# Moving the third output block's residual add from ScalarE and GpSimd to VectorE

**Trace summary.** The page is one execution under the profiler, slowest core; times in us unless marked ns, Lnnn a source line. Parts: engine busy times, 40 slices in busy tenths (PEclk is TensorE's granted clock), DMA queues, the critical chain, the costliest instruction groups (busy, mean ns, idle before and its releaser), DMA issues. The chain is left out here.

```text
span 3761.5 us, 50919 instructions
## 1 busy us (share of the span) xinstructions
PE 3479.3 (92%) x18272; PEld 3031.2 (81%) x18272; DVE 3157.4 (84%) x4807; ACT 1660.9 (44%) x2837; POOL 2017.1 (54%) x1298
## 2 busy tenths in 40 slices
PE   5998999889998899989999899998999989999899
PEld 4986779767897778977789677996779967699677
DVE  7987989879798797987989778898788977898877
ACT  2332744237432474424734256332564326543165
POOL 2543755437454475544745547455465545654455
PEclk9999999999999999999999999999999999999999
DMA  5214322143311332123321233212332133321323
GB/s 211 68 42 152 110 101 68 57 146 113 107 60 61 132 126 93 59 79 123 127 92 60 84 124 121 93 51 101 110 118 93 51 115 108 114 87 57 127 101 110
DMA packets 186283, 371.52 MB, mean 99 GB/s; under 512 B 7946, under 2 KB 9010, under 8 KB 185778
## 3 DMA queue, kind: packets, MB, share of 16 engines
q1 hardware_dynamic: 186034, 368.26, 28.6%
HBM read 267.56 MB, written 100.66 MB: 98 GB/s over the span
## 5 line engine op out<-in xcount | busy, mean ns | idle before, releaser
L441 POOL TENSOR_TENSOR t<-t 128x768 f32<-128x768 f32 x256 | 532.7, 2081 | 529.8 <-DVE t L813 529.8
L1092 PE MATMUL bank<-w_hi,x_hi 128*128 128x384 f32 x2322 | 784.0, 338 | 4.0 <-ACT x_hi L557 4.0
L434 POOL TENSOR_TENSOR x_lo<-xa,x_hi 128x512 fp32r<-128x512 f32 x363 | 498.0, 1388 | 540.1 <-ACT x_hi L557 540.1
L1093 PE MATMUL bank<-w_lo,x_hi 128*128 128x384 f32 x2322 | 785.1, 338 | 0.0
L970 DVE SCALAR_TENSOR_TENSOR bank<-big,wdw,bank 128x512 f32<-128x512 f32 x1072 | 747.8, 745 | 20.2 <-PE bank L1260 17.3
L562 ACT ACTIVATE t<-t 128x768 f32<-128x768 f32 x256 | 217.5, 850 | 869.9 <-POOL t L441 869.9
L502 POOL TENSOR_TENSOR prod<-prod 128x512 f32<-128x512 f32 x320 | 412.4, 1289 | 250.0 <-ACT prod L651 231.3
L823 DVE SCALAR_TENSOR_TENSOR kt<-t 128x384 f32<-128x384 f32 x256 | 545.0, 2129 | 0.0
L1097 PE MATMUL bank<-w_hi,x_lo 128*128 128x384 f32 x2322 | 536.5, 339 | 0.5 <-POOL x_lo L434 0.5
L1092 PEld LDWEIGHTS bank<-w_hi,x_hi 128*128 128x128 f32 x2322 | 437.3, 188 | 5.1 <-ACT x_hi L557 4.4
L1093 PEld LDWEIGHTS bank<-w_lo,x_hi 128*128 128x128 f32 x2322 | 436.5, 188 | 0.0
(11 more groups left out here) (131 smaller groups left out, 7078.8 us busy)
## 6 DMA issues: line engine op xcount, KB each, us to landing
xr<-x SPq DMA_DIRECT2D x128, 768.0 KB, 4.6
xa<-x SPq DMA_DIRECT2D x66, 768.0 KB, 6.2
x_scratch<-xr SPq DMA_DIRECT2D x64, 768.0 KB, 3.5
xa<-x_scratch SPq DMA_DIRECT2D x64, 768.0 KB, 6.1
xr<-x_scratch SPq DMA_DIRECT2D x64, 768.0 KB, 4.8
out<-xr SPq DMA_DIRECT2D x64, 768.0 KB, 3.5
big<-x SPq DMA_DIRECT2D x8, 768.0 KB, 10.1
w_raw<-wqkv_t SPq DMA_DIRECT2D x1, 1728.0 KB, 6.9
```

The costliest lines, as they stand in the source:

```text
L434: nc.gpsimd.tensor_tensor(dst, src, hi, ALU.subtract).then_inc(s_lo, 1)
L441: nc.gpsimd.tensor_tensor(a, a, b[:, :, ::-1, :], ALU.add).then_inc(s_add, 1)
L1092: nc.tensor.matmul(dst, hi(k), whi(k), start=first and k == 0, stop=False)
L1093: nc.tensor.matmul(dst, hi(k), wlo(k), start=False, stop=False)
```

**Timings so far.**

- time, median of 3 runs: 3766.07 us (3763.28 to 3771.29)
- profiled execution: 3763.28 us, span 3761.5 us
- PE (matmul) busy: 3479.3 us, 92%
- DVE (VectorE) busy: 3157.4 us, 84%
- POOL (GpSimd) busy: 2017.1 us, 54%
- ACT (ScalarE) busy: 1660.9 us, 44%
- granted TensorE clock, mean: 0.985

**Reference program.**

```python
x = x + _L0_conv_ref(_gn(x), Wq, bq, Wk, bk, Wv, bv, Wfc, bfc)   # linear attention, 6 heads, rotary q and k
x = x + _L1_conv_ref(_gn(x), fft_filter, w_in, w_dw, w_out)

def _L1_conv_ref(x, fft_filter, w_in, w_dw, w_out):
    t = jnp.einsum('bchw,oc->bohw', x, w_in)
    tp = t.reshape(b, hid, hb, P, wb, P)                          # 8 x 8 patches
    tf = jnp.fft.rfft2(tp, axes=(3, 5)) * fft_filter[None, :, None, :, None, :]
    t = jnp.fft.irfft2(tf, s=(P, P), axes=(3, 5)).reshape(b, hid, h, w)
    t = depthwise_3x3(t, w_dw)
    x1, x2 = (t[:, :hid // 2], t[:, hid // 2:])
    g = jax.nn.gelu(x1, approximate=False) * x2
    return jnp.einsum('bchw,oc->bohw', g, w_out)
```

**Modification.** The copy on ScalarE and the add on GpSimd are gone, with the semaphore between them and the wait that guarded `vt` at the start of an image. VectorE adds block 2 of chunk c-3 itself, in step c, behind its first three taps of chunk c-2.

```diff
-NPROJ = NCH - 1
...
-        proj_c = vt[:, :, :, 0:P].rearrange("p a k n -> p (a k) n")[:, 0:TPC, :]
...
-        s_proj = sem("s_proj")
...
-                def add_residual(c, loads, par):
-
-                    gp.wait_ge(s_xr[par], loads * 16)
-                    gp.wait_ge(s_proj, i * NPROJ + c + 1)
-                    mine = xr[:, par, 2].rearrange("p (a n) -> p a n", a=TPC)
-                    nc.gpsimd.tensor_tensor(mine, mine, proj_c, ALU.add).then_inc(s_res, 1)
-
...
                     if within(edge, 0, NCH, -1):
-                        for q in range(1, 3):
-                            add_product(c - 1, q)
-                    if 3 <= c <= NCH + 1:
-                        add_residual(c - 3, i * 12 + 7 + h + par, 1 - par)
-                    if within(edge, 0, NCH, -1):
-                        for q in range(3, POOL_TAPS - 1):
+                        for q in range(1, POOL_TAPS - 1):
                             add_product(c - 1, q)
...
-                if i > 0:
-                    act.wait_ge(s_res, (i * 16 - 2) * 3 + 9)
                 tile_a(i * NT, 0)
...
-                    if 3 <= c <= NCH + 1:
-                        act.wait_ge(s_out, (i * 16 + c - 3 + NCH) * 3 + 9)
-                        act.wait_ge(s_res, (i * 16 + c - 3 + NCH) * 3 + 6)
-                        nc.scalar.activation(proj_c, bank[OUTB][:, :].rearrange("p (a n) -> p a n", a=TPC), ACT.Copy)\
-                            .then_inc(s_proj, 1)
...
                         tap(c - 2, 6, 2, last)
                         tap(c - 2, 6, 0, last)
                         tap(c - 2, 7, 2, last)
+                    if within(edge, 0, NCH, -3):
+                        add_out(3, 2)
                     if gated:
                         tap(c - 2, 7, 0, last)
                         tap(c - 2, 8, 2, last)
```

**After the run.** The kernel now needs 0.93% more time.

| | before | after |
|---|---|---|
| time, median of 4 runs each | 3767.27 us (3763.28 to 3771.29) | 3801.27 us (3799.98 to 3806.09) |
| profiled execution | 3763.28 us, span 3761.5 us | 3797.91 us, span 3795.8 us |
| DVE busy | 3157.4 us | 3188.5 us |
| ACT busy | 1660.9 us | 1627.6 us |
| POOL busy | 2017.1 us | 1954.3 us |

The ratio is 1.0093 (95% interval 1.0076 to 1.011): about 34 us slower. The forecast was 3795 us, with a range of 3783 to 3805 us.

What follows compares the result with a forecast made beforehand. In an image's last stage VectorE's own work and a fixed 0.52 us round trip to TensorE were taken to set the 18.03 us step; 6 x 0.61 x 8 images = 29.3 us, so 3766 + 29 = 3795 us, range 3783 to 3805 us.

Steps and rivals of the forecast that it cites:

- the copy on ScalarE and the add on GpSimd are beside the path: In an image's last stage, where VectorE sets the pace, removing ScalarE's copy and GpSimd's add was taken as off the path.
- an add costs VectorE 0.61 us: Third residual add on VectorE, timed from its start to that of the next instruction: 0.61 us.
- the add is free in the last step but one of an image and paid in the last: VectorE idles 9.91 us behind the steady steps, TensorE late with projection: free; then TensorE waits 1.60 us for gated values: paid.
- paid in full in five steady steps: Five of the third add's seven runs an image lie in steady steps, each costing the full 0.61 us.
- The forecast 3.66 us an image: Added time in an image's last stage: six paid adds of 0.61 us, out of seven.
- a fixed round trip of 0.52 us to TensorE: VectorE idles 0.52 us before the second residual add: TensorE's next output block waits until the first add has read the PSUM bank.
- the 1.03 us: VectorE's tap reading the products, others about 0.7 us; GpSimd's relief might save 0.3 us, in the strongest not-slower case.
- the add costs the same anywhere on VectorE outside the round trip: The third add, placed outside the round trip when its block is ready, hides nothing and waits for nothing: 0.61 us.
- the forecast 29.3 us: Whole added time: 6 paid adds x 0.61 us x 8 images, in the images' last stages.

**Why the prediction was right in time and wrong in the loop.**

The main cause of the measured 34 us is VectorE's third add, 0.60 us a step. It lies between the tap that reads GpSimd's products (the products tap) and the wide gate product (the 128-partition multiplication at the end of a chunk's gate), and there a loop through VectorE, TensorE, ScalarE and GpSimd sets the step. It lengthened the last stage of an image from 132.4 to 135.7 us, 26.0 us in eight images; the other 8.3 us between the profiled spans lie outside that stage. With the add left out altogether, the kernel was at 0.9991 of the kernel before; with the add on VectorE while ScalarE and GpSimd kept as much work as before, at 1.0063, with the same stage of 135.7 us as in the changed kernel.

- That the copy on ScalarE and the add on GpSimd are beside the path: right. With equal work put back beside the new add the stage stayed at 135.7 to 135.8 us in seven of eight images, and with copy and adds all left out it was 132.3 us, 0.2 us less than before.
- That an add costs VectorE 0.61 us: right, 0.60 us in the trace, and the steady step went from 18.03 to 18.63 us.
- That the add is free in the last step but one of an image and paid in the last: right. VectorE's idle time in the first of them fell from 9.91 to 9.31 us, and in the last step TensorE's wait for the gated values rose from 1.60 to 2.20 us.
- That it is paid in full in five steady steps: it was in four. The fifth, which also holds three normalisations, grew by 0.3 us only (21.90 to 22.19 us), as these took 3.62 us instead of 3.93 us. The forecast 3.66 us an image were 3.25 us by the trace, 26.0 us in all eight instead of 29.3 us.
- That VectorE's own work and a fixed round trip of 0.52 us to TensorE set the pace, with no slack in the step: wrong. With a tap moved into the 0.52 us in the changed kernel, the idle time fell to 0.24 us, but the products tap grew from 1.05 to 1.33 us, and the step stayed at 18.66 us (kernel before with the same edit: 18.07 us). The missing term was the wait of 0.3 us inside the tap that reads GpSimd's products, which ended 0.55 us behind GpSimd's last subtraction in both kernels, whether the other tap was moved or not. The prediction saw the 1.03 us and took it for a cost that GpSimd's relief might lower. It was the sign of the loop: products tap, gate product, TensorE's taps and projection, ScalarE's normalisation and rounding, GpSimd's subtractions, products tap. Of it the add lengthened only the way from the products tap to the gate product: 7.90 + 10.75 = 18.65 us after, 7.31 + 10.77 = 18.08 us before.
- That the add costs the same anywhere on VectorE outside the round trip, which follows from that step: wrong. With the add moved behind the gate product and a tap moved into the gap of 0.52 us, the same instructions took 1.0009 of the time before (0.9998 to 1.002), with a step of 18.08 us. With the add moved alone it took 1.0068: the loop through GpSimd no longer bound the step then, the tap took 0.76 us, but the round trip still stood, and VectorE waited for TensorE's transform as well, at a step of 18.54 us. The loops lie within some 0.3 us of each other (18.65 us through GpSimd after the change, 18.54 us through TensorE's transform, and an estimated 18.35 us for VectorE's 17.83 us of work and the round trip of 0.52 us), so one move alone gained next to nothing.

So the number came out because in the place where the change put the add, both ways of counting give 0.6 us a step, and that was luck as far as the loop goes. It was luck too that the stage gave 26.0 us, less than the forecast 29.3 us, and unforecast stretches outside it added 8.3 us; the range would have held the time without them too (3767 + 26 = 3793 us).

What stays open: 8.3 of the 34.3 us between the two profiled spans lie outside the stage. They vary in kernels that are equal there: the span less the eight stages was 2701.7 us before, 2710.0 us after, and 2699.8 to 2707.5 us in six other variants that left the order between the stages alone. Most of the 8.3 us can be placed. The way to the first image's second stage took 272.3 us before and 275.3 us after, but 274.8 to 275.5 us in the six others, so there the kernel before was short. The way into the last stage was 3.3 us longer in the first image and 2.4 us in the sixth, at a granted clock of 0.89 and 0.88 instead of 0.97; with the copy and an equal add put back it was 59.4 us in one image too, against 56.9 us elsewhere. Each kernel has one such profile, so how often these pieces come in its other executions is not known. The kernel with the work put back had the changed kernel's stage of 135.7 us and a ratio of 1.0063 (1.0047 to 1.008), where the change had 1.0093 (1.0076 to 1.011), and the kernel before had a median of 3770.95 us in its 19 runs beside it, against 3767.27 us in the 4 beside the change. The 26 us are shown as the change's own; why the rest fell high in its runs was not settled.

**What to carry to other kernels.**

An instruction that takes longer in one place than the same instruction elsewhere may hold a wait: compare its end with the ends on the other engines before taking its length for work. When idle time on the busiest engine ends by another engine, follow every wait of the step, listed or hidden, and see which of them shrinks when work is moved into the other; two waits whose sum stays fixed (0.52 and 0.30 us, then 0.24 and 0.58 us) are the sign that the loop that sets the pace passes through the second. Work added to a nearly full engine should go where no such loop passes, and where two loops are close, both have to be opened in the same edit.

**What the runs showed of the hardware.**

VectorE and GpSimd hold each other up without a wait in any list. A tap with two SBUF operands took 0.75 us when none of GpSimd's subtractions was running and, where one lengthened it in a steady step, mostly 1.00 to 1.33 us, ending 0.54 to 0.57 us behind it. A tap of the same size with one operand in PSUM stayed at 0.75 us beside the same subtractions. Three 128x512 normalisations on VectorE took 1.45 us with GpSimd idle and 3.59 to 4.45 us in the last projection step of an image, beside GpSimd's work, whose own instructions there took about 1.45 us instead of 1.29 us. The Trainium skill, "SBUF — State Buffer", section "Who interferes with whom", has both: two SBUF inputs, and the two-port modes that a tensor_scalar may enter, contend with GpSimd for a shared pair of ports, as an exclusive lock. These traces agree with the lock. The normalisations took 3.93 us before, 3.62 us after the change and 4.45 us with the add behind the gate, though no edit touched them; they began at other moments of GpSimd's work each time, and that this made the difference was not tested.
